# Fourteen products of the identity, which nobody reads, in TensorE's waits ahead of the first projections

### Which function is being tuned?

```python
def _L0_gnn_ref(x, spatial_encoding, edge_encoding, Wq, Wk, Wv, bv, Wo, bo):
    q = (x @ Wq.T).reshape(b, n, NUM_HEADS, HEAD)
    k = (x @ Wk.T).reshape(b, n, NUM_HEADS, HEAD)
    v = (x @ Wv.T + bv).reshape(b, n, NUM_HEADS, HEAD)
    scores = jnp.einsum('bqhd,bkhd->bhqk', q, k) * scale + bias
    ...
    p = jax.nn.softmax(scores, axis=-1)
    out = jnp.einsum('bhqk,bkhd->bqhd', p, v).reshape(b, n, h)
    return out @ Wo.T + bo
...
h = jnp.maximum(_layernorm(x, axis=-1), 0.0)
x = x + _L0_gnn_ref(h, adj, adj, L0_gnn_Wq, L0_gnn_Wk, L0_gnn_Wv, L0_gnn_bv, L0_gnn_Wo, L0_gnn_bo)
h = jnp.maximum(_layernorm(x, axis=-1), 0.0)
x = x + _L1_gnn_ref(h, adj, ...)
h = jnp.maximum(_layernorm(x, axis=-1), 0.0)
x = x + _L2_gnn_ref(h, adj, ...)
h = jnp.maximum(_layernorm(x, axis=-1), 0.0)
x = x + _L3_gnn_ref(h, adj, ...)
```

### Which lines change?

TensorE issues fp32 products of the identity with itself (128 x 128) into the first 128 columns of `score_bank[0]`: five after `consts` has landed and before the wait for the first graph, three behind the transposes of the third graph, and six behind those of the fourth. No semaphore is waited for or raised by them, and no engine reads that place before the scores overwrite it.

```diff
+            def keep_busy(products):
+
+                for _ in range(products):
+                    pe.matmul(score_bank[0][:, 0:NODES], ident, ident, start=True, stop=True)
+
+
+            FILL = {-1: 5, 2: 3, 3: 6}
+
             def start_first_group():
 
+                keep_busy(FILL[-1])
                 for b in range(GROUP):
                     pe.wait_ge(h_made, b + 1)
                     for c in range(CHUNKS):
@@ -657,6 +666,7 @@
                                           ident)
                         if b + 1 == GROUP:
                             mm.then_inc(hT_made, 1)
+                    keep_busy(FILL.get(b, 0))
                 for m in range(CHUNKS):
                     project_q(0, m)
```

### What does the profiler show before the change?

The page is one execution under the profiler, slowest core; times in us unless marked ns, Lnnn a source line. Parts: engine busy times, 40 slices in busy tenths (PEclk is TensorE's granted clock), DMA queues, the critical chain, the costliest instruction groups (busy, mean ns, idle before and its releaser), DMA issues.

```text
span 369.5 us, 7604 instructions; the slowest of 8 cores (367.5 to 369.6 us)
## 1 busy us (share of the span) xinstructions
PE 343.3 (93%) x2496; PEld 296.1 (80%) x2496; DVE 268.7 (73%) x1074; ACT 218.0 (59%) x722; POOL 175.6 (48%) x250
## 2 busy tenths in 40 slices
PE   1798899999899999999999999999999997999985
PEld 1587688887788899898989988998988776888864
DVE  3738666889877887767666766777773496769994
ACT  3455876998543454645654433555444389959871
POOL 2131377586842547544554441476622207526562
PEclk9999989999999999999999999999999999999999
DMA  7962014220200044040018022005002000000101
GB/s 179 215 152 67 1 45 127 66 67 4 66 0 2 1 72 101 0 128 3 2 33 137 3 69 62 1 3 106 2 0 64 1 3 1 2 24 21 45 24 64
DMA packets 13078, 18.11 MB, mean 49 GB/s; under 512 B 880, under 2 KB 13040, under 8 KB 13040
## 3 DMA queue, kind: packets, MB, share of 16 engines
q1 hardware_dynamic: 12896, 17.44, 19.4%
q10 hardware_dynamic: 144, 0.20, 0.2%
HBM read 16.06 MB, written 1.57 MB: 48 GB/s over the span
## 4 chain that ended last, share of the span: by engine, by line
PE 74%; ACT 10%; DVE 9%; issue 2%; DMA 2%; POOL 1%; SPq 0%; POOLq 0%; DVEq 0%
PE bank L338 17%; PE bank L340 16%; PE bank L339 16%; ACT probs L722 6%; PE bank L594 5%; PE bank L472 4%; PE bank L609 4%; PE bank L607 4%; DVE probs L1079 3%; DMA weights<-weight 2%; PE bank L486 2%; PE bank L585 2%; PE bank L451 2%; DVE row_abs L1089 2%; ACT probsT L731 1%
## 5 line engine op out<-in xcount | busy, mean ns | idle before, releaser
L338 PE MATMUL bank<-weights_high,odd_high 128*128 128x384 f32 x240 | 91.0, 379 | 0.0
L339 PE MATMUL bank<-weights_low,odd_high 128*128 128x384 f32 x240 | 80.4, 335 | 0.0
L722 ACT ACTIVATE probs<-probs,neg_row_max 128x128 f32<-128x128 f32 x192 | 74.7, 399 | 6.0 <-DVE row_abs L1089 6.0
L946 POOL TENSOR_TENSOR probs<-probs,inv_kept 128x512 f32<-128x512 f32 x44 | 45.6, 1063 | 62.7 <-DVE inv_kept L1097 62.6
L340 PE MATMUL bank<-weights_high,odd_high 128*128 128x384 f32 x216 | 72.7, 336 | 0.0
L338 PEld LDWEIGHTS bank<-weights_high,odd_high 128*128 128x128 f32 x240 | 45.3, 189 | 3.2 <-issue 0.2
L339 PEld LDWEIGHTS bank<-weights_low,odd_high 128*128 128x128 f32 x240 | 45.3, 189 | 3.0
L1079 DVE CUSTOM_DVE_ANT_0 probs<-adj,bank 128x128 f32<-128x128 f32 x192 | 43.3, 281 | 3.5 <-PE bank L451 3.5
L340 PEld LDWEIGHTS bank<-weights_high,odd_high 128*128 128x128 f32 x216 | 40.5, 188 | 0.0
L1208 DVE TENSOR_TENSOR qT<-bank,vectors 128x384 f32<-128x384 f32 x48 | 26.6, 554 | 18.1 <-PE bank L340 18.1
L822 ACT ACTIVATE probsT<-bank,o_sum 128x384 f32<-128x384 f32 x24 | 13.9, 581 | 40.4 <-DVE bank L1256 40.4
(11 more groups left out here) (107 smaller groups left out, 825.9 us busy)
## 6 DMA issues: line engine op xcount, KB each, us to landing
weights<-weight SPq DMA_DIRECT2D x17, 576.0 KB, 4.7
vectors<-vector SPq DMA_DIRECT2D x19, 192.0 KB, 8.3
x<-x_in SPq DMA_DIRECT2D x8, 192.0 KB, 8.1
y_out<-x SPq DMA_DIRECT2D x8, 192.0 KB, 2.0
adj<-adj_in SPq DMA_DIRECT2D x2, 256.0 KB, 11.2
consts<-consts_in ACTq DMA_DIRECT2D x1, 192.0 KB, 3.3
```

The lines of the kernel that those rows point to most:

```text
L338: pe.matmul(to, left_high, right_high, start=c == 0, stop=False)
L339: pe.matmul(to, left_high, right_low, start=False, stop=False)
L722: ins = act.activation(probs[:, a % 2, h], probs[:, a % 2, h], ACT.Exp, scale=-1.0, bias=neg_row_max[:, a % 2, h:h + 1], accum_out=row_sum ...
L946: pool.tensor_tensor(probs[:, a % 2, at], probs[:, a % 2, at], inv_kept[:, a % 2, at].unsqueeze(2).to_broadcast([128, PER_CHUNK, NODES]), ...
```

### How fast was the old version?

| what | us or share |
|---|---|
| time, median of 3 runs | 372.11 (371.82 to 372.26) |
| the profiled execution: its time, its span | 371.52, 369.5 |
| spans of the 8 cores | 367.5 to 369.6 |
| granted clock of the cores | 1.0, and 0.995 on cores 3 to 5 |
| TensorE busy, of the span | 343.3 (93%) |
| VectorE, ScalarE, GpSimd busy | 268.7, 218.0, 175.6 |
| TensorE's share of the chain that ended last | 74% |
| TensorE busy in 0 to 4, 4 to 8, 8 to 12, 12 to 16 us | 0.00, 1.32, 2.04, 2.45 |
| `consts`: issued at, from issue to landing | 0.72, 3.3 |

### What happened to the run time?

Change in run time: -0.52%.

The changed kernel takes 369.93 us (median of 6 runs, 369.66 to 370.05), beside 371.84 us of the kernel before. The ratio is 0.9948, with a 95% interval of 0.9935 to 0.9961: 1.9 us or 0.5% less.

A forecast was written before the change was run, and what follows sets the result against it. The kernel waits for its first weight and splits until 13.53 us, then TensorE's 54 products set the end. Between 2.4 us won less 0.1 and only 0.7, it took 2.0 us as likeliest: 370.1 us, range 369.2 to 371.9.

The forecast's parts named there:

- A dozen products pay 0.2 us each, 2.4 us in all: At the first projections, a dozen of 54 products run at the slow step, costing about 0.2 us each, 2.4 us in all.
- A filler costs 0.22 us at the fast step and 0.42 at the slow one: An unread fp32 product of 128 columns on TensorE takes 0.22 us at the fast step, about 0.42 at the slow.
- What follows moves along: After the 54 products the chain is TensorE's until 28.6 us, then short steps, all moving along with the gain.
- The first five join the first transposes and raise the level there, the nine then cost little, and the first product isn't late: Nearly unbroken work by 8.4 us raises the level; the nine end at about 12.9 us; 2.4 us won, less 0.1.
- the second case of the prediction: Level rises only after the second spell: nine slow fillers, first product 1.7 us late, only 0.7 us of gain left.
- the prediction's two cases: Level up early, 2.4 us won less 0.1; or up only after the second spell, 0.7 us left.
- the case it leaned on: Level rises at or soon after 8.4 us, fillers end ahead of the splits, 2.4 us won, less 0.1.
- The other side, 373.8 us: Level rises only some 5 us into the real products; nine slow fillers push all by 1.7 us; slower: chance 0.12.

### Why was the prediction right, and where one step of it failed?

**The main cause.** TensorE's products run at one of two steps, 0.43 and 0.23 us for 512 columns. Before the change the engine came to its first projections, 54 products of queries and keys, at the slow one and ran 7 to 12 of them so, depending on the core. With the fillers (the fourteen unread products) it ran all 54 at the fast step, on all eight cores of the profiled execution. On the slowest core of each kernel the 54 products and the step to the next transposes took 14.79 us before (13.66 to 28.45) and 12.35 us after (14.19 to 26.54): 2.44 us less. The first product came 0.53 us later, behind the fillers. That leaves 1.91 us, and the measured difference of the times is 1.9 us (ratio 0.9948, interval 0.9935 to 0.9961). Both slowest cores had half the granted clock once more, for 3.4 us near 45 us, so that this cancels. With the nine products directly ahead of the projection alone the whole gain is there (0.9945), with the first five alone none of it (0.9998).

**A dozen products pay 0.2 us each, 2.4 us in all:** right, 2.44 us on the slowest core. The level depends on the core: the fast step began anywhere from 16.7 to 18.9 us in one execution. The Trainium skill says the like of repeated runs, in "TensorE: Matmul & The Clock Gate", section "What's actually happening": one kernel meets a different number of slow matmuls from run to run. The trace shows it from core to core: 7 to 12 over the eight cores of one execution.

**A filler costs 0.22 us at the fast step and 0.42 at the slow one:** right. Six records of three fillers took 1.28 us at the slow step, 0.43 for a filler. At the fast step six fillers made a stretch of 1.50 us and twelve one of 2.84, 0.22 for each more, and with twelve in place of six the last of the 54 products ended 1.2 us later.

**What follows moves along:** right. The next transposes came 1.91 us sooner on the slowest core and its span is 2.0 us shorter.

**The first five join the first transposes and raise the level there, the nine then cost little, and the first product isn't late:** this is the step that failed. In the changed kernel three of eight cores had the fast step at the third graph, and one of them lost it at 10.6 us. On the slowest the level rose only among the last six fillers, and the first product was 0.53 us late. The five alone gave a ratio of 0.9998: two of eight cores got the fast step from them, one at 8.5 us, and there it fell again at about 11.4, after the engine had worked 1.2 us out of 3. The sum came out near 2.0 us all the same, because the second case of the prediction (the nine run slow and push the first product by 1.7 us, leaving 0.7) was priced too high: the level rose before the slow fillers were through, and the push was 0.5 us. With the five left out the nine ran slow on three cores, and even there the first product came at 14.3 to 14.7 us, not at 15.3. The forecast of 370.1 us lies between the prediction's two cases, 369.8 and 371.4, and so does the measured 369.93. That it hits so closely is in part luck: the case it leaned on is not the one that the slowest core went through.

**The other side, 373.8 us:** the level would have had to wait for the real products. With the nine alone the real products ran at the fast step from 13.8 to 15.3 us on, at most two products in. So the fillers raise the level without the real products, on five of eight cores before the first of these.

### What carries over to other kernels?

Where TensorE meets a chain of products at its slow step after waits, count those products and multiply by the difference of the steps: that is all there is to win at that place, here 2.4 us. Put the filler directly ahead of the products that count, and long enough to reach them; work ahead of a later wait was lost here, and a little too much costs only what sticks out of the wait. With several cores look at all of them, since the level rises at a different time on each and the slowest sets the time.

### What did the runs show of the hardware?

- The clock fell on light work, not only on none. Near 43 us TensorE waits for the first probabilities of the attention. On core 3 before the change it was busy for 1.54 us of the 3 us around that wait, and the wait itself was 1.34 us; the granted clock was then at half, 1.2 GHz, for 3.4 us. With the wait filled by six more unread products (2.73 us busy of 3) none of the eight cores of the profiled execution had this fall.
- This fall costs a core 1.2 us. From the end of the 54 products to the end of the span it is 341.14 us in the mean of the 12 cores with the fall and 339.98 in that of the 44 without, over seven profiled executions.
- That wait is in every core, and the fall only in some (three of eight before, two of eight after, none of eight with twelve fillers behind the fourth graph). What chooses the core is open.
- A fall can come while the engine is at work. Core 5 of the changed kernel had been busy for 1.16 us of the 3 us up to 10.5 us, and its clock fell at 10.6 us in the middle of its fillers; it ran at half until 14.0 us although it worked without a pause in that time.
- The granted clock reads 1.00 up to its first recorded fall, even where the products stand 0.43 us apart, as core 3 of the kernel before has them from 13.66 us. The first level of a run has to be read from the distance of two starts.

```profile
12.00:16.00 4.00, 2.45 (x7) 1.88 (x7) 4.00 (x6) 2.34 (x4) 0.00 (x0) 1.00 1.03 302
```

- The two steps are near what the Trainium skill has in "TensorE: Matmul & The Clock Gate", section "Wait — 56ns, not 53.3ns?": 427 ns and 216 ns between starts for 512 columns. The trace has 0.43 us, and 0.23, a little more than the page.
